# A four-model graph network on one core: first GCN layer read linearly, POOL's index passes reordered, some normalisation work moved between engines

## The chip, the cores and the metric

The kernel runs on one core of one Trainium2 chip. The metric is the device time of one execution in microseconds (us), lower is better. In the text TensorE's rows are called PE, those of its weight loads PEld, VectorE is DVE, ScalarE is ACT, GpSimd is POOL, and SP is the engine that issues the direct DMAs.

## The reference

There are N = 50000 nodes with 128 features and E = 12500 edges, sorted by destination. Four graph models run in turn, each as x = layernorm(x + model(x)):

```python
x = layernorm(x + GCN(x))    # 3 layers, self loops, norm = dinv[src]*dinv[dst]
x = layernorm(x + GAT(x))    # 4 heads of 64, self loops, segment softmax
x = layernorm(x + MPN(x))    # 4 rounds: state += relu(segsum(relu(state@Wm+bm)[src])@Wu+bu)
x = layernorm(x + GINE(x))   # relu(h[src]+edge_attr), segment sum, two batch norms over all nodes
```

In the GCN, `dinv` is 1/sqrt(1 + number of incoming edges). A node that no edge points at has dinv = 1 and gets no messages, only its own self loop.

## The kernel before

**Two kinds of rows.** Most nodes have no incoming edge. Their rows go through all models with nothing but dense work: 98 *dense groups* of 512 nodes (the last of 336). The 12500 edges, padded to 12800, form 25 *edge groups* of 512 slots. The last slot of a run of edges with the same destination stands for that node, and its value through each layer is kept in DRAM tables (`gcn_table`, `gat_table`, `mpn_table`, `x3_table`) of 2 x 12800 rows: the first half holds the values of destination nodes by slot, the second half those of each edge's source node as if it had no incoming edges. A gather with `idx` picks, for each edge, the source's row from the first half if the source has a slot and from the second half if not.

**The stages.** Setup until 150 us makes weights, flags and index columns. Then one block holds the middle part with these phases:

- `src` (25 groups): the rows of the edges' sources go through the dense chain, and each stage's result is stored into the second halves of the tables. The gather of the input rows is a POOL indirect DMA (L1158, called at L1351) into one of US = 4 buffers; the group ends with `norm3` and its store L1220. Its first store is L1204.
- `place` (L1323): 100 indirect DMAs write each destination's slot number to `node_slot`. `look`: 100 more (L1158, `pos<-node_slot,src_i`) read it for each edge's source. From `node_slot` DVE also makes the mask L1864, which zeroes rows of destination nodes in the dense part (`inv3`, L1144).
- `fetch own`: 100 gathers of the destinations' input rows, which ACT scales by dinv (L1692) and SP stores.
- `gcn`: three layers of 25 groups. For each, four POOL gathers by `idx`, transposes (L719), a segmented scan and an addition on DVE, a product (L736), then `bias` on DVE (L1795), for layers 0 and 1 a Relu on ACT (L1705), for the last layer a residual and a layer norm. A layer's gathers wait until the whole layer before it is stored. Layer 0 also waits for all `src` input rows, all own rows and all look-ups.
- `gat`: 25 groups, UA = 3 in flight; `mpn`: four rounds of 25; `gine`: 25.
- `dense` (98 groups, UD = 7 in flight): runs beside all of these, with no order towards the edges except the mask. Its last step for a group is `gram`, eight PE records at L1490.

**Normalisation.** A layer norm of one group is: `res` on DVE (an addition, then four bn_stats L1123 and four bn_aggr L1128), `std` on ACT (L1135), `inv` on DVE (reciprocal L1141, shift L1146), `norm` on ACT (four ACTIVATEs, L1153). In the dense part and `src` there are three per group; after the second, POOL adds a vector (`gain`, L1361 and L1354).

**The order of the work.** Each engine runs one fixed list. `timetable` (L54 to L111) makes the lists when the program is built: it plays through the work with a cost in us per step, a `lag` for a DMA's landing, a rank (lowest first among what is ready) and seven PSUM banks. Each `add(key, engine, us, rank, *after, lag, fills, empties)` from L866 on is one step. The first 39 dense groups have ranks from 2000 on, below everything; the others have ranks that spread over `gat`, `mpn` and `gine`. At run time an engine waits at the head of its list, whatever stands behind.

After the middle part (2902 us) come the batch norm statistics, two passes of a small MLP, and the last normalisation with the stores of the output. The change doesn't touch their code.

## Time and profile before

| | |
|---|---|
| device time, median of 3 runs | 3889.31 us |
| lowest and highest | 3882.12 and 3897.00 us |
| the profiled execution | 3890.96 us, span 3889.3 us |
| mean granted TensorE clock | 0.871 |
| busy, share of the span | PE 73%, PEld 52%, DVE 61%, ACT 64%, POOL 49% |
| instructions | 54783 |
| DMA | 558 MB, 143 GB/s on average |

The span runs from the first to the last instruction of the profiled execution. An engine's busy share is an average over stages that differ much, so the profile is read stage by stage. The chain of work that ended last has only two pieces (the last scatter of the output), so it says nothing of the middle part, and the stages are read from tables by stretch and from timelines.

### The profile page before, as it was taken

How to read it: one execution, taken by the hardware profiler on the slowest of the kernel's cores; microseconds unless marked ns; L12 is line 12 of the kernel's file. 1: busy time of each engine (PE TensorE's matmuls, PEld its weight loads, DVE VectorE, ACT ScalarE, POOL GpSimd, SP SyncE). 2: the span in 40 equal slices, each digit the busy share in tenths (PEclk: the TensorE clock that was granted, in tenths of full speed). 3: DMA queues.
4: the chain of work that ended last, by engine and by line, in shares of the span. 5: the costliest groups of instructions: out<-in, count | busy, mean ns of one | idle time of the engine just before them, and what ended most of it. 6: DMA issues, size and time to landing. Idle time of an engine off the chain costs nothing. (4 is left out here: it accounts for less than half of the span.)

```text
span 3889.3 us, 54783 instructions
## 1 busy us (share of the span) xinstructions
PE 2845.4 (73%) x14557; PEld 2003.8 (52%) x14557; DVE 2373.7 (61%) x7905; ACT 2478.8 (64%) x5332; POOL 1921.1 (49%) x1984
## 2 busy tenths in 40 slices
PE   0476977988876877878889999977759999943310
PEld 0254755666755555555566667655544444423210
DVE  2653544578889777778777787778741111168741
ACT  0375878876654756656577777777726566679831
POOL 0387777366765654545266768670640000034476
PEclk9998988999986989888899999998969999965555
DMA  3222277476767212222156666663663343479740
GB/s 97 67 44 71 80 230 208 142 200 194 224 182 204 76 52 62 65 60 57 41 170 189 186 177 200 175 179 103 198 171 121 124 129 129 133 255 309 264 141 31
DMA packets 656286, 558.07 MB, mean 143 GB/s; under 512 B 60613, under 2 KB 525123, under 8 KB 655887
## 3 DMA queue, kind: packets, MB, share of 16 engines
q1 hardware_dynamic: 608034, 471.09, 39.9%
q0 software_dynamic: 48000, 84.01, 8.2%
q8 instruction: 110, 1.80, 0.2%
q14 instruction: 142, 1.16, 0.1%
HBM read 341.34 MB, written 221.49 MB: 145 GB/s over the span
## 5 line engine op out<-in xcount | busy, mean ns | idle before, releaser
L1158 POOL DMA_INDIRECT arena<-mpn_table,idx x400 | 433.7, 1084 | 148.5 <-issue 117.4
L1153 ACT ACTIVATE dense_x<-dense_rows,dense_shift,dense_rstd 128x128 f32<-128x128 f32 x1176 | 478.7, 484 | 21.5 <-DVE dense_shift L1146 20.9
L719 PE MATMUL bank<-ident,arena 128*128 128x128 f32 x1700 | 274.0, 300 | 219.7 <-DMA arena<-in_x,src_i 37.7
L719 PEld LDWEIGHTS bank<-ident,arena 128*128 128x128 f32 x1700 | 215.7, 155 | 299.7 <-issue 187.6
L2206 DVE BATCH_NORM_STATS2 ystat<-t 128x512 f32 (+2 forms) x123 | 85.2, 693 | 421.5 <-ACT t L2196 421.5
L1158 POOL DMA_INDIRECT arena<-gcn_table,idx x300 | 286.9, 956 | 106.2 <-issue 93.5
L725 PE MATMUL bank<-ident,t 128*128 128x128 f32 x492 | 118.8, 423 | 287.4 <-ACT t L2328 287.3
L1798 DVE TENSOR_TENSOR arena<-arena 128x512 f32<-128x512 f32 x350 | 268.6, 775 | 91.6 <-ACT arena L1632 72.1
L1626 ACT COPY arena<-bank 128x512 f32<-128x512 f32 x375 | 211.2, 581 | 171.1 <-PE bank L719 98.5
L1803 DVE TENSOR_TENSOR_SCAN arena<-arena 128x512 f32<-128x512 f32 x192 | 253.9, 1322 | 53.5 <-ACT arena L1730 33.8
L784 ACT ACTIVATE O<-t,shift,rstd 128x128 f32<-128x128 f32 x492 | 200.1, 480 | 121.8 <-POOL shift L771 121.7
L744 PE MATMUL bank<-t,V 128*128 128x512 f32 (+1 forms) x592 | 268.5, 600 | 7.3 <-ACT t L2187 7.2
L731 PE MATMUL bank<-bias,ones_bf 128*128 128x512 bf16 x519 | 207.6, 400 | 83.6 <-ACT arena L1626 22.5
L1123 DVE BATCH_NORM_STATS2 dense_st<-dense_rows 128x6 f32<-128x128 f32 x1176 | 256.5, 281 | 10.1
L2223 POOL TENSOR_TENSOR small<-small 128x1 f32<-128x1 f32 x1 | 0.6, 556 | 516.3 <-DVE small L2253 516.3
L725 PEld LDWEIGHTS bank<-ident,t 128*128 128x128 f32 x492 | 95.3, 220 | 311.0 <-ACT t L2328 174.3
L1626 ACT COPY dense_cols<-bank 128x512 f32<-128x512 f32 (+1 forms) x294 | 168.4, 580 | 83.8 <-PE bank L719 81.4
L1361 POOL TENSOR_TENSOR dense_hidden<-dense_x,c_all 128x512 f32<-128x512 f32 x98 | 120.8, 1234 | 203.6 <-ACT dense_x L1153 202.6
L744 PE MATMUL bank<-dense_cols,Wg 128*128 128x512 f32 x392 | 201.1, 621 | 20.5 <-ACT dense_cols L1626 14.6
L1798 DVE TENSOR_TENSOR arena<-arena,bank 128x512 f32<-128x512 f32 x225 | 148.3, 678 | 83.1 <-PE bank L736 80.5
L767 POOL TENSOR_TENSOR rstd<-vpe,neg_half 128x4 f32<-128x4 f32 x123 | 124.5, 1012 | 146.1 <-DVE vpe L761 146.0
L1632 ACT ACTIVATE dense_hidden<-bank,cb 128x512 f32<-128x512 f32 x196 | 133.1, 683 | 71.1 <-PE bank L744 69.7
(268 smaller groups left out, 7958.1 us busy)
## 6 DMA issues: line engine op xcount, KB each, us to landing
arena<-keep_row SPq DMA_DIRECT2D x225, 256.0 KB, 4.7
mpn_table<-arena SPq DMA_DIRECT2D x150, 256.0 KB, 3.4
gcn_table<-arena SPq DMA_DIRECT2D x125, 256.0 KB, 2.9
y_cols<-t SPq DMA_DIRECT2D x122, 256.0 KB, 2.1
t<-y_cols SPq DMA_DIRECT2D x122, 256.0 KB, 4.2
arena<-mpn_table SPq DMA_DIRECT2D x100, 256.0 KB, 3.2
dense_rows<-in_x SPq DMA_DIRECT2D x97, 256.0 KB, 3.3
x_nodes<-dense_x SPq DMA_DIRECT2D x97, 256.0 KB, 3.7
```

Source lines behind the costliest of these rows:

```text
L719: ins = nc.tensor.transpose(bank[:, j * P:(j + 1) * P], src[0:P, j, :], ident[0:P, 0:P])
L725: ins = nc.tensor.transpose(bank[0:P, j * D:(j + 1) * D], cols[:, j * P:(j + 1) * P], ident[:, :])
L731: nc.tensor.matmul(bank[0:P, 0:J * D].rearrange("p (j d) -> p j d", j=J), ones_bf[:, 0:P], bias3[:, row, :].unsqueeze(1).to_broadcast([128 ...
L744: ins = nc.tensor.matmul(bank[:, 0:C], w, cols[:, 0:C], start=(i == 0), stop=(i == len(parts) - 1))
L784: ins = nc.scalar.activation(dst[0:P, j, :], src[0:P, j, :], ACTF.Identity, bias=shift[u][0:P, j:j + 1], scale=rstd[u][0:P, j:j + 1])
L1123: ins = nc.vector.bn_stats(st[:, j, :], rows_[0:P, j, :])
L1153: ins = nc.scalar.activation(to[0:P, j, :], rows_[0:P, j, :], ACTF.Identity, bias=shift[:, j:j + 1], scale=rstd[:, j:j + 1])
L1158: return nc.gpsimd.indirect_dma_start(out=to, out_offset=None, in_=frm, in_offset=bass.IndirectOffsetOnAxis(ap=index, axis=0))
L1626: nc.scalar.copy(to, psum[b][:, 0:to.shape[1]]).then_inc(S(f"drained{b}"), 1)
L1632: nc.scalar.activation(to, psum[b][:, 0:to.shape[1]], ACTF.Relu, bias=bias).then_inc(S(f"drained{b}"), 1)
L1798: return nc.vector.tensor_tensor(out_, in0, in1, op)
L1803: return nc.vector.tensor_tensor_scan(summed(to), d0, d1, start, op0, op1)
```

## The change

Layer 0 of the GCN no longer gathers by `idx`. Its source rows are gathered from the input by POOL in a phase of their own (`fetch src`, three buffers), stored to the second half of `gcn_table[0]`, loaded from there both by the `src` chain (an SP load in place of its gather) and by layer 0 (an SP load of 512 rows), and scaled on ACT by the source's dinv. To have that, `node_slot` gets two columns, slot and dinv, so that a look-up of 8 bytes brings both; the look-ups have a semaphore for each of three groups in turn. Ranks on POOL are now: source gathers, placing, own gathers, look-ups. `place` waits for dinv, so it comes after it.

In GCN layers 0 and 1 the tables hold values scaled differently: the bias is added in the product's PSUM bank by four matmuls with one input row (sqrt of the degree times the bias) and ACT's Relu reads the bank and scales by dinv squared; DVE's `bias` goes. In `src`, `norm1` and `norm3` are four DVE scalings each instead of four ACTIVATEs. In the attention groups and in dense groups from 24 on, the second residual has mean zero, since the projection's weights and bias are centred in the setup; so POOL squares it, DVE sums the squares, and `inv` is the reciprocal alone. The costs of DMA landings in the timetable are raised. Its core:

```diff
-        node_slot = dram("node_slot", [N])
+        root_row = dram("root_row", [EP])
+        node_slot = dram("node_slot", [N, 2])
@@ setup, on DVE
+                    ch.after(nc.vector.tensor_reduce(centre[:, 0:2], fcw[:, :, :], AX.X, ALU.add))
+                    ch.after(nc.vector.tensor_reduce(centre[:, 2:3], rows[:, slot_fc, :], AX.X, ALU.add))
+                    ch.after(nc.vector.tensor_scalar(centre[:, :], centre[:, :], 1.0 / D, None, ALU.mult))
+                    for c in range(2):
+                        nc.vector.tensor_scalar(fcw[:, c, :], fcw[:, c, :], centre[:, c:c + 1], None, ALU.subtract)
+                    ch.after(nc.vector.tensor_scalar(rows[:, slot_fc, :], rows[:, slot_fc, :], centre[:, 2:3], None, ALU.subtract))
@@ setup, the initial table
-                    nc.vector.memset(none[:, :], -1.0).then_inc(S("none_ok"), 1)
+                    ch.after(nc.vector.memset(none[:, :, :], -1.0))
+                    nc.vector.memset(none[:, :, 1], 1.0).then_inc(S("none_ok"), 1)
@@ timetable (every lag of 2.5 becomes 3.6, of 2.0 becomes 3.5)
+        BY_SQUARES = NG // 4
+            squared = tag == 2 and phase == "dense" and k >= BY_SQUARES
+            if squared:
+                add((phase, "sq2", k), "POOL", 1.3, -6, (phase, "res2", k))
+                add((phase, "var2", k), "DVE", 0.75, rank, (phase, "sq2", k))
-            add((s, "gath", k), "POOL", 5.0, -2 if k < US else 400 + k, (s, "norm3", k - US), lag=2.0)
-            add((s, "xst", k), "SP", 0.4, rank, (s, "gath", k), lag=2.5)
+            add((s, "load", k), "SP", 0.4, rank - 9, (s, "norm3", k - US), ("fetch", "srcst", k), lag=3.6)
-            add((s, "norm1", k), "ACT", 1.7, rank, (s, "inv1", k))
+            add((s, "norm1", k), "DVE", 1.2, rank, (s, "inv1", k))
-            add(("place", "put", k), "POOL", 5.0, -1, lag=2.5)
-            add(("fetch", "look", k), "POOL", 5.0, 0, ("once", "placed", 0), lag=2.0)
-            add(("fetch", "own", k), "POOL", 5.0, 500 + k, ("fetch", "store", k - UF), lag=2.0)
+            add(("fetch", "src", k), "POOL", 5.0, -4, ("fetch", "srcst", k - UF), lag=3.5)
+            add(("fetch", "srcst", k), "SP", 0.4, 0, ("fetch", "src", k), lag=3.6)
+            add(("place", "put", k), "POOL", 5.0, -3, ("once", "dinv", 0), lag=3.6)
+            add(("fetch", "look", k), "POOL", 5.0, 1000 + k, ("once", "placed", 0), lag=3.5)
+            add(("fetch", "own", k), "POOL", 5.0, 10 * k + 5, ("fetch", "store", k - UF), lag=3.5)
+            if i == 0:
+                add((g, "scale", e), "ACT", 1.8, rank, (g, "load", e), ("fetch", "look", e))
+            else:
+                add((g, "gath", e), "POOL", 5.0, rank, (g, "T", e - U_), *whole, lag=3.5)
-            add((g, "prod", e), "PE", 0.9, rank, (g, "sum", e), fills=1)
-            add((g, "bias", e), "DVE", 1.4, rank, (g, "prod", e), (g, "store", e - U_), empties=["prod"])
+            add((g, "prod", e), "PE", 0.9 if final else 1.8, rank, (g, "sum", e), fills=1)
+                add((g, "relu", e), "ACT", 1.7, rank, (g, "prod", e), (g, "store", e - U_), empties=["prod"])
-            add((a_, "res", k), "DVE", 2.45, rank, (a_, "gp", k), empties=["gp"])
+            add((a_, "res", k), "DVE", 0.75, rank, (a_, "gp", k), empties=["gp"])
+            add((a_, "sq", k), "POOL", 1.3, rank, (a_, "res", k))
+            add((a_, "var", k), "DVE", 0.75, rank, (a_, "sq", k))
@@ helpers
+            def squares(pool, rows_, to):
+                nc.gpsimd.tensor_tensor(to, rows_, rows_, ALU.mult).then_inc(S("squared"), 1)
+            def mean_square(dve, key, n, L, u, P, J, squares_):
+                _, mv, _, _, _ = norm_small(L, u, P, J)
+                dve.wait_ge(S("squared"), n)
+                nc.vector.tensor_reduce(mv[:, :, 1], squares_[0:P, 0:J, :], AX.X, ALU.add).then_inc(S("variance"), 1)
+            def scaled_rows(act, n, L, u, P, J, rows_, to):
...
+                    ins = nc.scalar.activation(to[0:P, j, :], rows_[0:P, j, :], ACTF.Copy, scale=rstd[:, j:j + 1])
@@ gcn on SP, layers 0 and 1
+                                sp.dma_start(nm(gG[u]), slot_rows(gcn_table[0], k, 1)).then_inc(S(f"edge_in{u}"), 16)
+                                sp.dma_start(gX0[u][0:1, 0:GC], root_row[k * GC:(k + 1) * GC].rearrange("(o w) -> o w", o=1)).then_inc(S(f"edge_in{u}"), 16)
@@ gcn on POOL
-                        if k == 0 and i == 0:
+                        if k == 0:
                             pool.wait_ge(S("idx_ok"), 1)
-                            own_stored_all(pool)
-                            for u_ in range(min(US, EG)):
-                                pool.wait_ge(S(f"src_kept{u_}"), 16 * len(range(u_, EG, US)))
@@ gcn on PE
+                            if i < 2:
+                                for j in range(4):
+                                    ins = nc.tensor.matmul(psum[b][:, j * D:(j + 1) * D], gX0[u][0:1, j * 128:(j + 1) * 128],
+                                                           (rowb0, rowb1)[i][0:1, :], start=False, stop=True, skip_group_check=True)
@@ gcn on ACT
+                            for j in range(4):
+                                ins = nc.scalar.activation(nm(gG[u])[:, j, :], nm(gG[u])[:, j, :], ACTF.Copy,
+                                                           scale=found[:, 4 * k + j, 1:2])
@@ src on DVE, norm1 and norm3
+                                for j in range(4):
+                                    ins = nc.vector.tensor_scalar(nm(sX[u])[:, j, :], nm(sG[u])[:, j, :], mv[:, j, 0:1], rstd[:, j:j + 1],
+                                                                  ALU.subtract, ALU.mult)
```

## Rows read from the trace of the kernel before

**Rows 1.** By stage: stretch, length, busy us by engine, clock, DMA share, GB/s.

```profile
150.80:949.00 798.20, 638.29 (x3769) 479.44 (x3769) 434.50 (x1932) 597.70 (x1440) 542.44 (x552) 0.92 0.52 147
949.00:1101.00 152.00, 130.87 (x881) 105.59 (x880) 124.35 (x410) 104.10 (x271) 103.27 (x108) 0.98 0.71 205
1101.00:1263.00 162.00, 102.20 (x515) 86.53 (x515) 142.75 (x504) 64.61 (x164) 99.80 (x103) 0.70 0.67 190
1263.00:1969.00 706.00, 573.76 (x2799) 399.75 (x2797) 541.00 (x1332) 455.81 (x852) 334.82 (x294) 0.87 0.21 59
1969.00:2481.00 512.00, 470.75 (x2867) 353.22 (x2868) 391.13 (x1165) 388.48 (x840) 362.79 (x329) 0.99 0.66 192
2481.00:2742.00 261.00, 202.19 (x1086) 143.45 (x1084) 210.46 (x744) 190.97 (x443) 118.55 (x110) 0.92 0.46 134
2742.00:2902.00 160.00, 110.65 (x645) 92.70 (x645) 97.74 (x240) 83.72 (x222) 105.14 (x106) 0.81 0.76 215
```

**Rows 2.** Groups of POOL's index work: busy, mean ns, idle before.

```profile
L1323 POOL DMA_INDIRECT node_slot<-slot_f,dst_s x100 | 97.8, 978 | 29.1 <-issue 29.1
L1158 POOL DMA_INDIRECT arena<-gcn_table,idx x300 | 286.9, 956 | 106.2 <-issue 93.5 <-PE bank L719 7.7 <-DMA gcn_table<-arena 4.6
L1361 POOL TENSOR_TENSOR dense_hidden<-dense_x,c_all 128x512 f32<-128x512 f32 x97 | 119.7, 1234 | 203.6 <-ACT dense_x L1153 202.6
```

**Rows 3.** Timeline of POOL: start, length, instruction, idle before, releaser.

```profile
310.26 0.97 POOL L1323 DMA_INDIRECT node_slot<-slot_f,dst_s  x1 [0.30 <-issue]
...
798.95 0.97 POOL L1158 DMA_INDIRECT arena<-gcn_table,idx  x1 [7.18 <-issue]
...
943.34 1.18 POOL L1361 TENSOR_TENSOR dense_hidden<-dense_x,c_all 128x512 f32<-128x512 f32 x1 [10.74 <-ACT dense_x L1153]
949.08 0.97 POOL L1158 DMA_INDIRECT arena<-gcn_table,idx  x1 [4.56 <-DMA gcn_table<-arena]
```

**Rows 4.** Timeline of the SP queue, first store and last stores of source groups.

```profile
464.32 0.39 SPq L1204 DMA_DIRECT2D gcn_table<-arena  x1
...
893.62 0.36 SPq L1220 DMA_DIRECT2D x_table<-arena  x1
```

**Rows 5.** Timeline of DVE at the mask of the dense rows.

```profile
325.26 0.86 DVE L1864 TENSOR_SCALAR nmask<-bank 128x392 f32<-128x392 f32 x1 [40.20 <-PE bank L1520]
```

**Rows 6.** Stretches of rows 1, only the Gram matmuls L1490, eight a dense group.

```profile
150.80:949.00 798.20, 29.27 (x208) 26.75 (x208) 0.92 0.52 147
...
1263.00:1969.00 706.00, 22.43 (x136) 19.92 (x136) 0.87 0.21 59
```

**Rows 7.** Busy time in a stretch with little but dense work.

```profile
330.00:450.00 120.00, 112.62 (x683) 84.66 (x681) 66.66 (x334) 101.64 (x237) 91.12 (x95) 0.99 0.26 72
```

**Rows 8.** The Gram matmuls of that stretch.

```profile
L1490 PE MATMUL bank<-dense_x 128*128 128x129 f32 x104 | 14.2, 278 | 1.2 <-ACT dense_x L1153 1.1
```

**Rows 9.** Groups of instructions whose kind is removed, added or moved.

```profile
L1123 DVE BATCH_NORM_STATS2 dense_st<-dense_rows 128x6 f32<-128x128 f32 x1164 | 253.9, 281 | 10.0
L1128 DVE BATCH_NORM_AGGREGATE dense_mv<-dense_st 128x2 f32<-128x6 f32 x1164 | 111.3, 158 | 43.9 <-issue 1.2 <-DVE dense_st L1123 0.5
L1795 DVE SCALAR_TENSOR_TENSOR arena<-bank,dinv,rowb 128x128 f32<-128x128 f32 x200 | 55.6, 341 | 15.7 <-PE bank L736 15.3 <-issue 0.3
L1153 ACT ACTIVATE arena<-arena,src_shift,src_rstd 128x128 f32<-128x128 f32 x300 | 122.1, 483 | 2.6 <-DVE src_shift L1146 2.3
L1692 ACT ACTIVATE own_scaled<-own_rows,dinv 128x128 f32<-128x128 f32 x100 | 31.8, 390 | 10.7 <-DMA own_rows<-in_x,dst_g 10.7
L1411 POOL TENSOR_TENSOR arena<-arena 128x512 f32<-128x512 f32 x25 | 35.9, 1437 | 0.6 <-DVE arena L1798 0.6
```

**Rows 10.** Timeline of DVE in the setup: a scaling and a reduction.

```profile
2.26 0.23 DVE L325 TENSOR_SCALAR ident<-iota_f 128x128 f32<-128x128 f32 x1
...
35.58 0.69 DVE L330 TENSOR_REDUCE att<-attp 128x8 f32<-128x512 f32 x1
```

**Rows 11.** Who waited for whom in the attention stage: us in total, times, longest.

```profile
POOL arena L1158 <- ACT arena L1153: 102.6, 18, 11.2
```

More of the change, by code:

```diff
@@ L966, in build @@
             else:
-                add((g, "norm", e), "ACT", 1.7, rank, (g, "bias", e))
-            add((g, "store", e), "SP", 0.4, rank, (g, "norm", e), lag=2.5)
+                add((g, "relu", e), "ACT", 1.7, rank, (g, "prod", e), (g, "store", e - U_), empties=["prod"])
+            add((g, "store", e), "SP", 0.4, rank, (g, "norm" if final else "relu", e), lag=3.6)
         for k in range(EG):
@@ L972, in build @@
             whole = [("gcn", "store", e_) for e_ in range(2 * EG, GE)] + src_done
[L973 to L975 removed]
+            add((a_, "load", k), "SP", 0.4, rank, (a_, "gp", k - U_), *(whole if k < U_ else []), lag=3.6)
+            add((a_, "gath", k), "POOL", 5.0, rank, (a_, "head1", k - U_), *whole, lag=3.5)
+            add((a_, "own", k), "POOL", 5.0, rank, (a_, "norm", k - U_), *whole, lag=3.5)
             add((a_, "T", k), "PE", 0.9, rank, (a_, "gath", k), (a_, "own", k), fills=2)
@@ L1056, in build @@
                 phase, step, k = key
-                if step in names and not (phase == "mpn" and step == "state" and k < ME - EG):
+                if step in names and not (phase == "mpn" and step == "state" and k < ME - EG) and not (phase == "gat" and step == "res" or phase == "dense" and step == "res2" and k >= BY_SQUARES):
                     n += 1
                     turn[key] = n
+        centred = {key for key in order["DVE"] if key[0] == "src" and key[1] in ("inv1", "inv3")}
+        centred |= {key for key in order["DVE"] if key[0] == "gat" and key[1] in ("var", "inv") or
+                   key[0] == "dense" and key[1] in ("var2", "inv2") and key[2] >= BY_SQUARES}
+        for first in ("res1", "inv1"):
+            names = {"res1": ("res1", "res2", "res3", "res", "state"), "inv1": ("inv1", "inv2", "inv3", "inv")}[first]
+            own = [key for key in order["DVE"] if key in turn and key[1] in names and key not in centred]
+            for n, key in enumerate(own):
+                turn[key + ("uncentred",)] = n + 1
+        src_norms = [key for key in order["DVE"] if key[0] == "src" and key[1][0:4] == "norm"]
+        turn.update({key: n + 1 for n, key in enumerate(src_norms)})
+        squared_turn = {key: n + 1 for n, key in enumerate([key for key in order["POOL"] if key[1] in ("sq2", "sq")])}
         for phase, step, engine in (("mpn", "sum", "DVE"), ("mpn", "shift", "DVE"), ("mpn", "state", "DVE"), ("gcn", "res", "DVE")):
```

285 lines of the change are left out of this document (182 added, 103 removed).

## The prediction, made before the change was run

> **What bounds the kernel now.** I began with the table by stage [rows 1]. The kernel's middle part, from 151 to 2902 us, is the one that the change touches. TensorE is busy for 81% of it (2229 of 2751 us), DVE for 71%, ACT for 69% and POOL for 61%, so no engine bounds it as a whole: the chain of edge stages sets its length, and dense groups fill the engines beside it. The reader should see which stage has which limit. Before 949 us TensorE is 80% busy and its clock is at 0.92; from 1969 to 2481 us it is 92% busy. From 1101 to 1263 us DVE is 88% busy and the clock falls to 0.70.
>
> Then I followed POOL, which issues the indirect DMAs one after another. A gather or scatter takes 0.96 to 0.98 us and 0.3 us passes before the next [rows 2], so one per 1.25 to 1.28 us. Four passes of 100 each (gather source rows, place slots, look slots up, gather own rows) plus the first GCN layer's 100 gathers all stand on this one queue. The placing ends at 310 us, layer 0 starts at 799 us and layer 1 at 949 us [rows 3]. Before layer 0 every source row must be in the table, and a source group's buffer is freed only when that group's whole chain is done, because its gather fills that buffer. The 21 groups after the first four take from 464 to 894 us [rows 4], 20.5 us each. That is the bound of this stage: POOL has the gathers to issue and waits for buffers. While the placing ran, DVE stood still for 40.2 us waiting for the mask [rows 5], with no source group to work on and all seven dense buffers full.
>
> **The change part by part.** The durations are of the profiled execution, 3891.0 us (span 3889.3), which is 1.7 us above the median of the runs, 3889.3.
>
> *Layer 0 without gathers.* It reads the source rows linearly and scales them by a looked-up factor, so 100 POOL gathers go (125 us of queue) and so does the barrier on all tables ahead of it. Source rows come through three buffers of their own; the chain loads them by SP. POOL's queue until layer 1 becomes: 300 gathers at 1.25 us = 375, 100 placings at 1.28 = 128, 25 source gains and some 20 dense gains at about 1.4 us = 63, together 566 us. From 151 us this ends at 717. I add 15 us for stores that a buffer waits for. Then the last group must land, be scaled, summed, multiplied and stored before layer 1 can gather; at the present boundary between layers 0 and 1 this costs 10.7 + 1.2 + 4.6 = 17 us [rows 3]. Layer 1 starts at about 749 instead of 949: **-200 us**. The source chain must be done by then as well. It now starts at once and has 598 us; at the present 20.5 us a group it needs 512. It leaves 86 us of slack.
>
> *What must be made up.* Of dense groups 26 were done at 949 us (208 Gram matmuls, eight a group [rows 6]). The mask now follows all 25 source gathers and the placing: 151 + 125 + 128 + gains, so about 430 us instead of 325, and until then only seven dense groups can be in flight. A dense group costs TensorE about 10 us: 112.6 us of busy time [rows 7] held 13 last steps [rows 8], but seven of these groups had been largely done before, so I count 11 whole ones. Work of the stage now: 638 us of TensorE busy [rows 1] plus 27 us of new bias matmuls (below). In 598 us at 88% busy, between the 80% of this stage and the 94% of [rows 7], it can do 526 us. So 139 us, some 14 dense groups, move behind 749 us. Later idle TensorE time is 60 us in layer 2, 132 in the attention stage, 59 in the last message round and 49 in the last edge stage [rows 1]; I take half of the 139 us as hidden there, **+70 us** (ends: 0 and +139).
>
> *Source normalisation on DVE.* 200 ACTIVATEs of 483 ns leave ACT [rows 9], 97 us; as many DVE scalings of 0.23 us [rows 10] come, 46 us, in a stage where DVE is 54% busy: 0. The scaling in layer 0 gives ACT back 100 x 0.39 = 39 us: 0, as ACT was at 75% here.
>
> The Trainium skill, SBUF — State Buffer, "SBUF: two separate sides", says that a DVE operation in a two-port mode locks POOL out, so that it cannot write DMA descriptors. By that rule the 200 scalings could each hold up one of POOL's indirect DMAs by their own length, 46 us in all. No row here has such a DVE operation beside a gather.
>
> *Bias in GCN layers 0 and 1 on TensorE.* DVE loses 200 instructions of 341 ns [rows 9], 68 us; TensorE gains 200 short matmuls. No row shows one with a single input row. From below they cost 0, from above what a full one does: the Gram matmuls have 14.2 us of busy time for 104 records [rows 8], 0.137 us each, and two records an instruction, so 400 x 0.137 = 55 us in both layers. I take the upper end, since output of the same size leaves the array; 27 us is counted above. The other 27 fall in layer 1, where POOL issues for 125 of 152 us and TensorE idles for 21: 0 to +27, and I take 0, as POOL's queue is nearer to the bound.
>
> *Squares on POOL instead of moments.* In 74 dense and 25 attention groups DVE drops four moment and four aggregation instructions, 4 x 0.281 + 4 x 0.158 = 1.76 us [rows 9], plus the shift, 0.2 us, and gets a reduction of 0.69 us [rows 10]: -1.27 us a group. In the attention stage a group takes 706 / 25 = 28.2 us, and 0.7 dense groups (17 in all [rows 6]) go beside it: 1.27 x 1.7 = 2.2 us less DVE each, 54 us if DVE set the pace. It is 77% busy, so it does so in part only. Against it stands the longer way to the norm, for which POOL already waits 102.6 us [rows 11] ahead of own gathers: one POOL square of 1.23 to 1.44 us [rows 2, 9] and two more hand-overs, behind gathers of up to 5 us. Ends -54 and +40; I take **-15 us**.
>
> The Trainium skill, GPSIMD Engine Reference, "Engine selection", sends two-input elementwise work to VectorE, as POOL is about twice as slow. The trace agrees: 1.44 us on POOL [rows 9] against the 0.69 us of a DVE pass [rows 10]. By this rule alone the trade of 1.96 us of DVE time for 0.69 plus 1.4 would be a small loss of 0.1 us a group, 10 us.
>
> *Setup.* Six small DVE instructions in the weights' block, about 1.5 us, **+1.5 us**; the doubled initial table is stored beside other waits: 0. The landing times in the timetable move only the order; I price that at 0, ends -30 and +60, by nothing better than that the one wait of [rows 5] cost 40 us.
>
> Sum: -200 + 70 - 15 + 1.5 = -143.5, so 3891.0 - 143.5 = 3747.5; against the median 3889.3, **3746 us**. As a check: the middle part would be 2607 us with 2229 + 55 us of TensorE work, 88% busy, below the 92% that one stage holds for 512 us.
>
> **The rivals.**
> 1. *The backlog is paid in full.* TensorE becomes the bound after 749 us: all 139 us and the 27 us of layer 1 count and the attention stage gains nothing: -200 + 139 + 27 + 1.5 = -32.5, so 3857 us. For it: 92% busy in the first rounds. Against: 300 us of idle time elsewhere.
> 2. *The source chain becomes the bound.* With more than 24 us a group it ends after 749. At 27 us, which more DMA traffic could bring (DMA is 52% busy in this stage [rows 1] and the same bytes move in three quarters of the time), it ends at 841, -92 us later: 3746 + 92 less 40 of backlog done meanwhile = 3798 us. Against: it is unhindered by dense work until 430 us.
> 3. *Each new DVE scaling holds up POOL's next indirect DMA* by its own 0.23 us, 200 times on the queue that sets layer 1: 3746 + 46 = 3792 us. Nothing in the rows speaks for it or against it.
> 4. *All gaps fill.* The backlog hides wholly and DVE pace counts in full: -200 - 54 + 1.5 = -252, 3637 us.
> 5. *The overlap does not come.* An in-order wait in the new order (SP or DVE behind the mask, or the own gathers behind their stores) gives back what was won: about 3889 us.
> 6. *Slower: squares at the head of POOL's queue.* A POOL instruction that waits for a dense result has waited 203.6 / 97 = 2.1 us on average [rows 2]. With 1.3 us of its own a square would then cost 3.4 us of the queue, 99 of them 337 us. In the attention stage and the message rounds gathers stand behind it. It undoes the 143.5 us once 43% of that is on the path; at 60% it gives 3746 + 202 = 3948 us. Against it: the idle time in front of such instructions is mostly time in which no gather was ready.
>
> **How the numbers follow.** Forecast 0.48 (3690 to 3800), rival 1: 0.17, rival 2: 0.07, rival 3: 0.05, rival 4: 0.08, rival 5: 0.06, rival 6: 0.09. About 0.5%, 19 us, is what a measurement here can tell from no change. Faster is the sum of the forecast and rivals 1 to 4, 0.85; same 0.06; slower 0.09. The range leaves out rivals 5 and 6 and ends at 3860, and reaches down to 3640, next to rival 4.
>
> **What would show it.** Right: no gathers by idx before layer 1; its first one near 749 us; the mask near 430 us; about 12 dense groups out by then (96 Gram matmuls); the attention stage of some 690 us, with the last message round and the last edge stage fuller on TensorE; clock above 0.871. Wrong: a source chain that ends after 749 us; the indirect DMAs of POOL longer than 0.98 us in that stage; idle time of POOL in front of the squares far over 2 us each; the attention stage longer than 706 us.

## The result, and the profile after

The changed kernel takes 3820.8 us (median of 4 runs, 3817.6 to 3823.3) against 3885.7 for the kernel before on the same chip: ratio 0.983, 95% interval 0.980 to 0.986. It is faster by 65 us (1.7%), where 143 were forecast. The two profiled executions have spans of 3889.3 and 3816.0 us, 73.3 apart; the accounts below are made against these.

The stages of the changed kernel, in the form of [rows 1] (stretch, length, then busy us of PE, PEld, DVE, ACT and POOL, clock, DMA share, GB/s). In order: all until layer 1, layer 1, layer 2, attention, three message rounds, the last round, the edge stage:

```profile
153.50:773.40 619.90, 526.01 (x3139) 398.95 (x3140) 372.15 (x1534) 428.40 (x1060) 436.48 (x440) 0.94 0.67 189
773.40:932.00 158.60, 157.15 (x1132) 133.43 (x1131) 105.53 (x335) 104.72 (x283) 105.18 (x109) 1.00 0.72 202
932.00:1145.20 213.20, 147.84 (x859) 114.86 (x857) 173.27 (x613) 112.08 (x276) 109.39 (x113) 0.90 0.56 156
1145.20:1858.40 713.20, 585.99 (x3012) 418.06 (x3013) 562.62 (x1108) 481.65 (x944) 389.37 (x343) 0.90 0.22 63
1858.40:2389.90 531.50, 494.15 (x3020) 367.70 (x3018) 397.55 (x1012) 395.98 (x881) 394.63 (x359) 0.99 0.63 184
2389.90:2652.60 262.70, 207.24 (x1127) 148.99 (x1126) 208.68 (x682) 193.28 (x462) 138.50 (x125) 0.91 0.48 136
2652.60:2832.40 179.80, 116.20 (x677) 95.11 (x675) 95.18 (x206) 85.86 (x231) 108.97 (x112) 0.78 0.70 194
```

Beside [rows 1], layer 1 starts at 773 instead of 949 us, and then every later stage is longer, by 7, 51, 7, 20, 1 and 20 us (with the stages of the kernel before cut at 949.1, 1100.8, 1262.8, 1969.0, 2481.0, 2742.4 and 2902.6 us). Of 176 us won before layer 1, 105 are given back after it. Layer 1 is the one stage with no room on TensorE (157.15 of 158.60 us).

The Gram matmuls L1573, eight records a dense group, until layer 1, in layer 1, in layer 2, and in the attention stage (compare [rows 6]):

```profile
153.50:773.40 619.90, 14.46 (x104) 12.76 (x104) 0.94 0.67 189
773.40:932.00 158.60, 9.62 (x72) 8.82 (x72) 1.00 0.72 202
932.00:1145.20 213.20, 7.14 (x48) 6.35 (x48) 0.90 0.56 156
1145.20:1858.40 713.20, 24.76 (x176) 22.85 (x176) 0.90 0.22 63
```

So 13 dense groups are done at layer 1 where 26 were, and 9, 6 and 22 follow, where 7, 2 and 17 did. The timeline of POOL around the start of layer 1 and of DVE at the mask (compare [rows 3, 5]):

```profile
735.31 0.94 POOL L1215 DMA_INDIRECT found<-node_slot,src_i  x1 [0.30 <-issue]
767.39 1.18 POOL L1444 TENSOR_TENSOR dense_hidden<-dense_x,c_all 128x512 f32<-128x512 f32 x1 [31.14 <-ACT dense_x L1202]
773.35 0.96 POOL L1215 DMA_INDIRECT arena<-gcn_table,idx  x1 [4.79 <-issue]
...
464.32 0.86 DVE L1990 TENSOR_SCALAR nmask<-bank 128x392 f32<-128x392 f32 x1 [16.74 <-PE bank L1607]
```

The last look-up goes out at 735 us and layer 1 starts 38 us later: the queue is as long as forecast (732), the tail behind it twice as long (17). Six groups of layer 0 are not yet stored when the last look-up goes out. The last of these stores is issued 3.4 us before layer 1's first gather:

```profile
769.90 0.36 SPq L1327 DMA_DIRECT2D gcn_table<-arena  x1
```

The groups of the new instructions (busy, mean ns, idle before and what ended it):

```profile
L1969 DVE TENSOR_SCALAR arena<-arena,src_mv,src_rstd 128x128 f32<-128x128 f32 x200 | 63.3, 390 | 1.7
L1630 PE MATMUL bank<-rowb,arena 1*128 1x128 f32 x400 | 60.4, 292 | 0.0
L1169 POOL TENSOR_TENSOR dense_hidden<-dense_rows 128x512 f32<-128x512 f32 (+1 forms) x74 | 79.7, 1081 | 165.2 <-DVE dense_rows L1911 164.5
L1175 DVE TENSOR_REDUCE dense_mv<-dense_hidden 128x4 f32<-128x512 f32 (+1 forms) x74 | 49.5, 672 | 26.0 <-POOL dense_hidden L1169 26.0
L1215 POOL DMA_INDIRECT own_rows<-in_x,dst_g x100 | 96.7, 967 | 56.1 <-issue 29.3 <-DMA gcn_table<-own_scaled 26.8
L1215 POOL DMA_INDIRECT arena<-gat_table,idx_own x100 | 108.2, 1082 | 106.8 <-ACT arena L1211 79.4 <-issue 27.0
```

### The profile page after: what moved, and what is told of

Same layout as the page of the kernel before. It is cut to its first block and busy times, and to the rows that moved or that the text cites. A ratio compares the mean times of both kernels' runs of the same rounds, so it can differ in the third digit from the quotient of the medians.

```text
span 3816.0 us, 54739 instructions
## 1 busy us (share of the span) xinstructions
PE 2850.5 (75%) x14958; PEld 2019.6 (53%) x14958; DVE 2349.3 (62%) x7073; ACT 2394.2 (63%) x5237; POOL 1936.1 (51%) x1983
## 5 line engine op out<-in xcount | busy, mean ns | idle before, releaser
L1202 ACT ACTIVATE dense_x<-dense_rows,dense_shift,dense_rstd 128x128 f32<-128x128 f32 x880 | 359.8, 486 | 23.2 <-DVE dense_shift L1195 20.5
L1911 DVE TENSOR_TENSOR arena<-arena 128x512 f32<-128x512 f32 x350 | 282.3, 813 | 89.6 <-ACT arena L1727 52.5
L1916 DVE TENSOR_TENSOR_SCAN arena<-arena 128x512 f32<-128x512 f32 x192 | 267.1, 1391 | 27.7 <-ACT arena L1727 20.2
L742 PE MATMUL bank<-bias,ones_bf 128*128 128x512 bf16 (+1 forms) x519 | 204.7, 394 | 77.8 <-ACT dense_cols L1727 19.6
L1215 POOL DMA_INDIRECT arena<-gcn_table,idx x200 | 190.5, 953 | 100.6 <-issue 60.3
L1721 ACT COPY dense_cols<-bank 128x512 f32<-128x512 f32 x294 | 167.7, 582 | 89.6 <-PE bank L730 89.0
L755 PE MATMUL bank<-dense_cols,Wg 128*128 128x512 f32 (+1 forms) x392 | 201.6, 623 | 11.6 <-ACT dense_cols L1721 9.8
L1159 DVE BATCH_NORM_STATS2 dense_st<-dense_rows 128x6 f32<-128x128 f32 x880 | 191.9, 281 | 7.6
L1916 DVE TENSOR_TENSOR_SCAN arena<-arena,bank 128x512 f32<-128x512 f32 x96 | 122.2, 1273 | 108.8 <-PE bank L730 108.3
L755 PE MATMUL bank<-t,V1n 128*128 128x512 f32 x392 | 177.4, 595 | 0.0
```

What stands on the lines that cost most here:

```text
L742: nc.tensor.matmul(bank[0:P, 0:J * D].rearrange("p (j d) -> p j d", j=J), ones_bf[:, 0:P], bias3[:, row, :].unsqueeze(1).to_broadcast([128 ...
L755: ins = nc.tensor.matmul(bank[:, 0:C], w, cols[:, 0:C], start=(i == 0), stop=(i == len(parts) - 1))
L1159: ins = nc.vector.bn_stats(st[:, j, :], rows_[0:P, j, :])
L1202: ins = nc.scalar.activation(to[0:P, j, :], rows_[0:P, j, :], ACTF.Identity, bias=shift[:, j:j + 1], scale=rstd[:, j:j + 1])
L1215: return nc.gpsimd.indirect_dma_start(out=to, out_offset=None, in_=frm, in_offset=bass.IndirectOffsetOnAxis(ap=index, axis=0))
L1721: nc.scalar.copy(to, psum[b][:, 0:to.shape[1]]).then_inc(S(f"drained{b}"), 1)
```

## The experiments

Two numbers are used for each kernel: when a stage starts (its first indirect DMA, or for the end of the middle part the first DVE instruction on the Gram matrix) and how many dense groups are done by then (Gram records, eight a group). The first four runs were to tell a paid backlog from a fixed price of the other parts.

**Layer 0's restructuring alone** (`layer0_only`). All other parts of the change undone:

```diff
-        BY_SQUARES = NG // 4
+        BY_SQUARES = NG
-                add((g, "relu", e), "ACT", 1.7, rank, (g, "prod", e), (g, "store", e - U_), empties=["prod"])
+                add((g, "norm", e), "ACT", 1.9, rank, (g, "bias", e))
-            add((a_, "sq", k), "POOL", 1.3, rank, (a_, "res", k))
-            add((s, "norm1", k), "DVE", 1.2, rank, (s, "inv1", k))
+            add((s, "norm1", k), "ACT", 1.7, rank, (s, "inv1", k))
```

> The changed kernel with everything but layer 0's restructuring undone: bias added on DVE again and the GCN rows scaled in place on ACT, moments of the squared sums back on DVE (dense groups and attention), source normalisations 1 and 3 back on ACT, the timetable's landing times as before. Theory (POOL's shorter chain is worth about 175 us and most of it is paid back by the dense groups put off): first source gather of layer 1 near 775 us, 12 to 14 dense groups behind at that point, time 3790 to 3850 us, ratio to the kernel before 0.975 to 0.99. Rival A (the bias matmuls and the squares are what eats the gain): 3750 to 3790 us, as 55 us of TensorE work and the POOL detour are gone. Rival B (the landing times or DVE's lighter load carry much of the measured gain): 3850 to 3890 us.

Measured: 4022 us, ratio 1.035 (1.033 to 1.037), slower than the kernel before. No theory had that. Layer 1 starts at 757 us, but the last edge stage takes 451 us in place of 160, with 22 dense groups in it.

**Bias on DVE again** (`bias_dve`), the second pair of lines above alone.

> The changed kernel with one part undone: in GCN layers 0 and 1 the bias comes on DVE again and ReLU with the scale reads SBUF. Theory: layer 1, in which TensorE is 99% busy, gets 20 to 27 us shorter, but DVE's 35 us more in it and its load in layer 2 give most back; total within 15 us of the changed kernel, to either side. Rival A (the bias matmuls cost their TensorE time on the path): 27 to 55 us faster than the changed kernel, 3765 to 3793 us.

Measured: 3787.5 us, ratio 0.974 (0.972 to 0.976), 33 us below the changed kernel. Layer 1 starts at 760 us. That is in rival A's range.

**26 dense groups fewer**, in both kernels, each of these groups only loaded and stored:

```diff
+        NW = NG - 26
-        for k in range(NG):
-            d, rank = "dense", 2000 + k if k < NG * 2 // 5 else GE + (k - NG * 2 // 5) * (EG + ME + EG // 2) / (NG - NG * 2 // 5)
+        for k in range(NW):
+            d, rank = "dense", 2000 + k if k < NW * 2 // 5 else GE + (k - NW * 2 // 5) * (EG + ME + EG // 2) / (NW - NW * 2 // 5)
```

> The kernel before, in which 26 of the 98 dense groups are only loaded and stored again, with no chain and no Gram matmuls (this part of the computation is left out), the ranks of the others spread as before. Measures what a dense group costs where all the others stay. Theory: layer 0 still ends near 949 us with 26 groups done, as POOL sets it; the 26 missing groups shorten only the rest, by 7 to 10 us each, so 3620 to 3700 us. Rival C (dense groups fit into gaps and cost little): above 3750 us.

> The changed kernel with the same 26 dense groups only loaded and stored (this part of the computation is left out). Theory (the gain of layer 0 is paid back through the dense groups that it puts off): with less dense work left for the stages behind, the gap to the kernel before with the same groups left out grows from 65 us to between 90 and 150 us, so 3500 to 3590 us. Rival A (a fixed price of bias matmuls, squares or landing times eats the gain): the gap stays at 50 to 80 us.

Measured: 3893.6 us (ratio 1.0005, 0.999 to 1.002) and 3648.4 us (0.938, 0.936 to 0.940). Both are above the ranges of the theory, (the first is in that of rival C), and the gap between them, 245 us, is outside those of the theory and of rival A. In the kernel before, 26 groups less save nothing: the third and the last message round and the edge stage, with two, no and no dense groups, still take 171, 181 and 169 us, so their length has a floor, and the earlier stages got more groups than before. In the changed kernel the same edit saves 172 us. A price of a dense group that holds everywhere does not exist; where the order puts it counts. These two runs alone did not decide between the theories.

The next four undid one part each, to find what the first run lost.

```diff
@@ lags_old: every lag of the steps
-lag=3.6
+lag=2.5
@@ moments_dense
-        BY_SQUARES = NG // 4
+        BY_SQUARES = NG
@@ gat_moments
-            add((a_, "res", k), "DVE", 0.75, rank, (a_, "gp", k), empties=["gp"])
-            add((a_, "sq", k), "POOL", 1.3, rank, (a_, "res", k))
-            add((a_, "var", k), "DVE", 0.75, rank, (a_, "sq", k))
+            add((a_, "res", k), "DVE", 2.45, rank, (a_, "gp", k), empties=["gp"])
@@ src_act (norm1 and norm3)
-            add((s, "norm1", k), "DVE", 1.2, rank, (s, "inv1", k))
+            add((s, "norm1", k), "ACT", 1.7, rank, (s, "inv1", k))
```

> The changed kernel with one part undone: the landing times in the timetable are the old ones (2.0 and 2.5 us in place of 3.5, 3.6 and 4.8). Theory now (the run with only layer 0's restructuring did 21 dense groups in the last edge stage, at 13.8 us each, because the plan thought the stages before shorter than they are and left the groups behind): this kernel too leaves 10 to 20 groups to the last edge stage, which takes 250 to 400 us in place of 180; total 3880 to 3980 us. Rival D (the groups were left over because DVE and ACT had more to do, and the landing times are harmless): 3800 to 3840 us, 6 to 8 groups in the last edge stage.

> The changed kernel with one part undone: all dense groups take the second normalisation's moments on DVE again, none has its squares on POOL. Theory (landing times place the groups; the squares only lighten DVE): layer 2, where DVE is the bound, and the attention stage get 10 to 40 us longer together; total 3820 to 3870 us. Rival D (DVE's load is what left the groups over): 3890 to 3960 us. Rival A (the detour over POOL lengthens the chain): 3780 to 3815 us.

> The changed kernel with one part undone: the attention stage takes its moments on DVE again, with no squares on POOL. Theory: 25 groups by 1.3 us of DVE are 32 us in a stage that DVE fills to 79%, so the attention stage 0 to 30 us longer, total 3815 to 3850 us. Rival A (the detour over POOL and the third engine in the chain cost more than DVE saves): 3790 to 3815 us.

> The changed kernel with one part undone: source normalisations 1 and 3 are on ACT again, 4 by 0.48 us in place of 4 by 0.39 us on DVE, plus the shift on DVE. Theory: layer 0 alone changes; the run with only layer 0's restructuring had 8 dense groups done at layer 1 where the changed kernel had 13, at 757 us in place of 773. If ACT's load is the reason, this kernel has 8 to 11 done, and the total is 3830 to 3870 us; if the landing times are (rival), 13 done at about 773 us and a total within 12 us of the changed kernel.

Measured: `lags_old` 3825 us (ratio 0.983), 4 us from the changed kernel and within the intervals, so no worth of the landing times shows and my theory of them fell. `moments_dense` 3952 (1.015) went to its rival D, `gat_moments` 3965 (1.018) was 115 us above all that I had written, `src_act` 3864 (0.993) is in its theory's range. Undoing the squares in the attention stage brings back some 1.3 us of DVE in each of 25 groups and costs 144 us, and not in the attention stage (697 us, shorter than before): the last edge stage takes 372 us. The queue of SP in that run, the loads of dense groups at the end:

```profile
2680.34 0.63 SPq L1246 DMA_DIRECT2D dense_rows<-in_x  x1
2727.66 0.63 SPq L1246 DMA_DIRECT2D dense_rows<-in_x  x1
2769.79 0.63 SPq L1246 DMA_DIRECT2D dense_rows<-in_x  x1
2809.46 0.62 SPq L1246 DMA_DIRECT2D dense_rows<-in_x  x1
2850.11 0.63 SPq L1246 DMA_DIRECT2D dense_rows<-in_x  x1
2890.54 0.63 SPq L1246 DMA_DIRECT2D dense_rows<-in_x  x1
2932.64 0.63 SPq L1246 DMA_DIRECT2D dense_rows<-in_x  x1
```

They come one at a time, 40 to 47 us apart, and each follows the store of the group before it. The stretch, as a whole:

```profile
2604.70:2976.20 371.50, 230.97 (x1115) 167.03 (x1115) 138.18 (x381) 153.84 (x385) 126.33 (x126) 0.72 0.37 104
```

TensorE is 62% busy at a clock of 0.72, all others less. In SP's list the last eight loads are of groups 45, 52, 59, 66, 73, 80, 87 and 94: every seventh, all of one buffer. Group 38 is the last one with a rank of the lowest class (2038), and it is in that buffer. As long as anything else is ready it is passed over, and the seven groups after it in the same buffer can't start before it ends. In the kernel before, 26 groups are done at layer 1 and this buffer is never far behind: the last 16 loads are of groups 80 to 97, nearly in order. With 13 done, group 38 starves; the last groups are then a chain with nothing beside it. `layer0_only` has two such buffers, and a load every 21 us.

To test this, the boundary of the lowest class was moved, and nothing else:

```diff
-            d, rank = "dense", 2000 + k if k < NG * 2 // 5 else GE + (k - NG * 2 // 5) * (EG + ME + EG // 2) / (NG - NG * 2 // 5)
+            d, rank = "dense", 2000 + k if k < 27 else GE + (k - 27) * (EG + ME + EG // 2) / (NG - 27)
```

> The changed kernel with the attention stage's moments back on DVE, and with 27 dense groups in place of 39 at the lowest rank (2000 and up). New theory S (one of the seven dense buffers starves: group 38 stands last in rank, so groups 45, 52, 59 and on behind it in the same buffer start late, and the last six to eight of them run one after the other at about 41 us each): with group 38 out of the lowest class the chain at the end goes, loads of dense groups end before 2700 us, the last edge stage takes 160 to 190 us in place of 372, total 3815 to 3860 us in place of 3965. Rival (DVE's added load as such costs the 144 us): 3930 us or more.

> Layer 0's restructuring alone, with 27 dense groups in place of 39 at the lowest rank. Theory S: the chain of starved groups goes, the last edge stage takes 150 to 200 us in place of 450, total 3860 to 3910 us in place of 4022, so layer 0's restructuring alone is worth between 30 us and nothing: its dense groups are put off, and the stages behind take them at their full price. Rival (without the other parts of the change the later stages cannot take the groups at all): 3970 us or more.

> The changed kernel with 27 dense groups in place of 39 at the lowest rank, nothing else. Theory S: in the changed kernel the starved buffer just catches up before the last edge stage ends, so little is left to gain, 3795 to 3830 us. Rival: if the starved buffer also costs the changed kernel much of its forecast gain, 3740 to 3790 us.

> The kernel before with 27 dense groups in place of 39 at the lowest rank. A control for what a new order of the dense groups does by itself. Theory S: no buffer starves in the kernel before, as 26 groups are done at layer 1; here more groups are drawn into layer 0 (32 in place of 26 done at layer 1, which then starts some 80 us later) and fewer are left for the message rounds; 3860 to 3910 us. Rival (any new order moves the time by 100 us and more, so the comparisons above tell nothing): under 3800 or over 3980 us.

Measured: `gat_moments_27` 3799.7 us (ratio 0.976, 0.973 to 0.978), 165 us less than with 39 and 15 below its range; `layer0_only_27` 3865.2 (0.993, 0.990 to 0.995), 157 less; `after_27` 3796.1 (0.974, 0.971 to 0.977), 25 less than the changed kernel (36 by the ratios); `before_27` 3945.0 (1.013, 1.011 to 1.015). The starved buffer is shown: its loads now end at 2643 us in `gat_moments_27`, and the last edge stage takes 169 us. It also cost the changed kernel something, within what theory S expected at its lower end. `before_27` came out 52 us slower, outside what I wrote: 32 groups are drawn in before layer 1, which starts at 1039 us. The control says that the order alone is worth 1%, so parts can be compared only without the starved buffer, and a difference of 1% or less may be order too.

`layer0_only_27` is the cleanest view of the backlog. Three message rounds, and the last one:

```profile
1760.90:2417.40 656.50, 605.50 (x3631) 452.12 (x3631) 478.22 (x1595) 500.42 (x1099) 366.45 (x340) 0.97 0.56 159
2417.40:2732.20 314.80, 260.72 (x1455) 188.45 (x1455) 243.48 (x932) 244.27 (x572) 124.57 (x117) 0.94 0.43 121
```

Their Gram matmuls (L1569):

```profile
1760.90:2417.40 656.50, 44.99 (x328) 41.33 (x328) 0.97 0.56 159
2417.40:2732.20 314.80, 18.81 (x128) 16.38 (x128) 0.94 0.43 121
```

Layer 1 starts 191 us earlier than in the kernel before, with 8 groups done in place of 26. The middle part ends at 2884 us, 19 earlier. So 172 us were given back for 18 groups, **9.6 us each**, against 9.9 of TensorE's time that I had counted for one. The kernel before has 39 groups in the lowest class, though. The stretches from layer 1 to the end of the middle part of four kernels that all have 27 there, `before_27`, `layer0_only_27`, `after_27` and `src_act_27`:

```profile
1038.60:2954.40 1915.80, 1517.18 (x8315) 1128.80 (x8313) 1456.22 (x4122) 1228.40 (x2625) 1102.27 (x1040) 0.88 0.49 140
757.90:2884.00 2126.10, 1766.75 (x9916) 1317.09 (x9914) 1627.34 (x4988) 1452.12 (x3177) 1128.31 (x1066) 0.91 0.47 132
774.30:2817.80 2043.50, 1719.17 (x9818) 1284.62 (x9816) 1537.99 (x3951) 1375.48 (x3071) 1238.98 (x1159) 0.92 0.48 136
762.70:2810.50 2047.80, 1736.87 (x10039) 1299.49 (x10037) 1565.86 (x4064) 1402.93 (x3147) 1247.72 (x1162) 0.93 0.48 137
```

The first two have 66 and 90 groups left at layer 1: 210 us for 24 groups, 8.8 us each. The last two have 85 and 89 left, and 4 us for four groups is far from a full price. So nearly the full price is what layer 0's restructuring paid; it is not a constant of the kernel. The rounds have 57 groups here and 40 in the kernel before (29 and 11), and take 971 us in place of 773; TensorE is 92% busy in the first three, the same share as in [rows 1].

The last six runs asked what each other part is worth without the starved buffer, and whether an order can do better.

```diff
@@ hold_27: in the changed kernel, 27 groups in the lowest class
-            add((d, "xT", k), "PE", 0.45, rank, (d, "load", k), fills=1)
+            add((d, "xT", k), "PE", 0.45, rank, (d, "load", k), *([("gcn", "res", GE - 5)] if 26 <= k < 39 else []), fills=1)
@@ best_15: bias on DVE, 15 groups in the lowest class, squares from group 12 on
-        BY_SQUARES = NG // 4
+        BY_SQUARES = NG // 8
```

`bias_27`, `moments_dense_27` and `src_act_27` are the edits above with 27 groups in the lowest class, `best_13` is the bias on DVE with 13.

> The changed kernel with 27 groups at the lowest rank and the bias on DVE again in GCN layers 0 and 1. To be set against the changed kernel with 27, 3796 us. Theory (the bias matmuls take TensorE time that the path pays, half or more of their 55 to 60 us): 25 to 40 us faster, 3756 to 3771 us. Rival (undoing them helped only by giving the starved buffer another order): 3785 to 3810 us.

> The changed kernel with 27 groups at the lowest rank and all dense moments on DVE again, to be set against 3796 us. With 39 groups at the lowest rank this edit cost 131 us. Theory (those were the starved buffer's): 3796 to 3825 us here. Rival (74 groups by 1.3 us of DVE are really on the path, about 95 us): 3860 to 3900 us.

> The changed kernel with 27 groups at the lowest rank and source normalisations 1 and 3 on ACT again, to be set against 3796 us. Theory (three dense groups fewer are done at layer 1, each worth about 11 us later): 3820 to 3845 us. Rival (the 43 us that this edit cost before were order alone): 3785 to 3810 us.

> The changed kernel with 27 groups at the lowest rank, and in the written-out order no dense group from 26 to 38 starts before the third-last residual of layer 2. Theory (dense work is conserved: what layer 2 does not do, the stages behind do at about 11 us a group): layer 2 takes 170 to 185 us in place of 209, two to five groups fewer are done at the attention stage, and the total stays within 20 us of 3796. Rival (dense groups cost layer 2 more than they cost elsewhere, so holding them back gains): 3755 to 3775 us.

> The changed kernel with the bias on DVE again in GCN layers 0 and 1, 15 dense groups in place of 39 at the lowest rank, and squares on POOL for 86 dense groups in place of 74. Theory (the work is conserved and only moves between stages, the 12 more groups of squares are worth 0.5 us each): within 15 us of the run with the bias on DVE and 27 groups at the lowest rank (3765 us), 3750 to 3780. Rival (an order that takes the groups in the attention stage, rather than at the end, wins most of the rest): under 3745 us.

> The changed kernel with the bias on DVE again in GCN layers 0 and 1 and 13 dense groups in place of 39 at the lowest rank, squares as in the changed kernel. Theory: 3750 to 3785 us, no buffer starves. Rival: under 3745 us.

| kernel | us | ratio to before, 95% interval | beside | worth of the part, by ratios |
|---|---|---|---|---|
| `after_27` | 3796.1 | 0.974 (0.971 to 0.977) | | |
| `bias_27` | 3764.8 | 0.968 (0.965 to 0.972) | `after_27` | bias matmuls cost 0.5%, 21 us |
| `moments_dense_27` | 3832.5 | 0.985 (0.981 to 0.989) | `after_27` | squares of dense groups gain 1.1%, 44 us |
| `gat_moments_27` | 3799.7 | 0.976 (0.973 to 0.978) | `after_27` | squares of attention 0.2%, within the intervals |
| `src_act_27` | 3798.8 | 0.977 (0.973 to 0.980) | `after_27` | source norms 0.3%, within the intervals |
| `hold_27` | 3792.9 | 0.976 (0.972 to 0.979) | `after_27` | none |
| `best_15` | 3746.8 | 0.963 (0.960 to 0.967) | `bias_27` | order and 12 more groups of squares together gain 0.5%, 20 us |
| `best_13` | 3770.4 | 0.971 (0.968 to 0.975) | `bias_27` | none |

The medians give 31 us for the bias matmuls and 36 for the squares; with 39 groups in the lowest class the bias matmuls cost 33. `src_act_27` went to its rival: the 43 us that this part seemed to be worth were order. `moments_dense_27` fell between its two theories, near the first. Of the 33 us by which its middle part is longer, 27 are in layer 2 (237 us in place of 209, at a clock of 0.79 in place of 0.84). Yet 1.1% is no more than the 1.3% that an order alone did in `before_27`, so the worth of the squares is likely and not shown beyond doubt. In `hold_27` layer 2 takes 195 us in place of 209, where 170 to 185 were expected, and completes one group in place of five; the total is the same. The work is moved, not saved. `best_15` is the fastest kernel here and takes 2.0% less than the changed one by the ratios; it came out 3 us below the 3750 that I gave as the end of the theory's range.

The timelines of POOL ahead of layer 1 tell where the bias matmuls cost. In `bias_27`:

```profile
723.64 0.94 POOL L1216 DMA_INDIRECT found<-node_slot,src_i  x1 [0.30 <-issue]
738.68 1.19 POOL L1442 TENSOR_TENSOR dense_hidden<-dense_x,c_all 128x512 f32<-128x512 f32 x1 [14.10 <-ACT dense_x L1203]
756.78 0.97 POOL L1216 DMA_INDIRECT arena<-gcn_table,idx  x1 [16.91 <-issue]
```

Layer 1 starts at 757 us in place of 774 in `after_27`, and layer 1 itself takes 152 us in place of 160. All four runs with the bias on DVE and 39 or 27 groups in the lowest class start layer 1 at 757 to 760 us, all runs with the matmuls at 763 to 779.

## Why the prediction was right in direction and twice too high

**Layer 0 without gathers: -200, measured -176.** The mechanism held: no gather by `idx` before layer 1, 300 gathers and 100 placings at 1.24 to 1.30 us each on POOL, waits for own stores 27 us in place of 15, the last look-up at 735 (732 forecast). The tail, 17 us, was mis-sized: 38. Without the bias matmuls layer 1 starts 13 to 18 us earlier: the last look-up goes out at 724 in place of 734 (`bias_27` beside `after_27`) and the tail is 33. I had taken the tail from the boundary of two layers [rows 3], where one group's chain has the engines nearly alone; here the last groups pass between dense work on a TensorE that is 85% busy. The mask comes at 464 us, 34 later than forecast: the placing ends at 438, and 26 us pass from there to the mask, where 14 did before [rows 3, 5].

**The backlog: +70, half of 139. This step failed.** The count was right (13 groups put off, 14 forecast; 13 done at layer 1, 12 forecast). The half was wrong: later idle time of TensorE did not hide it. After layer 1, 105 us are given back where 70 less the 15 of the squares, 55, were forecast. With layer 0's restructuring alone it is nearly the full price, 8.8 to 9.6 us a group. I had counted the later idle time of TensorE (300 us) as room. It isn't: in layer 2 DVE is 88% busy [rows 1] and a dense group brings DVE work too, in the message rounds TensorE is at 92% already, and the rest of the idle time stands, as I read it, where the edge chain waits for itself; no run tests that. `hold_27` shows that keeping dense work out of one stage only sends it on. So the gap of 70 us between the forecast (-143.5) and the spans (-73.3) is 51 us after layer 1 (backlog, squares and bias matmuls together) and 23 us at the start of layer 1, less 3 us after the middle part. The 105 us are a net sum: with the 36 to 44 us of the dense groups' squares, which the forecast had at nothing, some 145 us would have been given back for 13 groups. That is an estimate.

**Bias matmuls: 0 in layer 1, 27 in layer 0.** The price of one was right (60.4 us of busy time for 400 records, 0.151 each, forecast 0.137), what it costs the time was not: 21 to 33 us in all, where the forecast had only half of layer 0's 27 as part of the backlog. I took POOL's queue as the bound of layer 1. TensorE was, at 99%.

**Squares: -15 in the attention stage, nothing elsewhere.** DVE saves what was forecast (0.672 us for a reduction, forecast 0.69). In the attention stage undoing it costs 4 us by the medians and 7 by the ratios, within the intervals; in the 74 dense groups, where I gave it nothing, 36 to 44. The attention stage takes 713 us in place of the 690 forecast, and is longer than the 706 that I had named as a sign of a wrong forecast; it holds 22 dense groups and not 17.

**Source normalisation on DVE: 0, measured 3 us of gain by the medians and 12 by the ratios,** within the intervals, though a scaling takes 0.39 us on average and not 0.23: I had priced an instruction with two scalars per partition by one with a constant. DVE had the room. **Landing times: 0,** measured 4 us, within the intervals. **Setup: +1.5,** layer 0's first gather comes 2.7 us later.

**The rivals.** Rival 1, full payment, had the mechanism that came nearest, and gave 3857. It was too high by 36 us. Part of that is luck: it had layer 1 start 23 us too early, and 166 us given back where 105 were; the squares of the dense groups, which it put at nothing, are 36 to 44 of these 61. Rival 2: x_table's last store of a source group is at 619 us, so the source chain isn't the bound. (Its sum has a slip: 25 groups of 27 us from 151 us on end at 826 us and not at 841, so it should have given 3783.) Rival 6: a square of the dense groups does wait 2.2 us on POOL and runs 1.08, 3.3 us of the queue where 3.4 were priced, but POOL waited for the norm ahead of own gathers 79 us in place of 103 [rows 11], so no loss by it shows.

Rival 3: POOL's indirect DMAs beside the 200 scalings take 0.964 and 0.967 us, as without them [rows 2]. The Trainium skill, SBUF — State Buffer, "SBUF: two separate sides", lets a DVE operation in a two-port mode lock POOL out; the indirect DMAs of this trace show no sign of it with these scalings: between 186 and 619 us the 74 that overlap one take 0.98 us on average, and so do the 212 that don't. What the trace does show is the hold the other way round, between a scaling and an elementwise instruction of POOL:

```profile
431.68 2.48 DVE L1969 TENSOR_SCALAR arena<-arena,src_mv,src_rstd 128x128 f32<-128x128 f32 x4
431.99 1.30 POOL L1432 TENSOR_TENSOR arena<-arena,c_all 128x512 f32<-128x512 f32 x1
443.82 1.10 DVE L1969 TENSOR_SCALAR arena<-arena,src_mv,src_rstd 128x128 f32<-128x128 f32 x4
L1969 DVE TENSOR_SCALAR arena<-arena,src_mv,src_rstd x200: 315/343/1907, 186.7 to 618.2; 128x128 f32<-128x128 f32 x100
```

Four scalings take 2.48 us where a POOL addition runs and 1.10 where none does. Seven of the 200 overlap such an addition; each ended 0.1 us after it, and four of them lasted 1.26 to 1.91 us, against a median of 0.343 (the last line gives shortest, median and longest in ns). It is rare here, and makes some 0.03 us of the distance between the median and the mean of 0.39.

The Trainium skill, GPSIMD Engine Reference, "Engine selection", sends two-input elementwise work away from POOL. By that rule the squares would be a small loss; the measurement speaks against it for this kernel, 36 to 44 us of gain in the dense groups. A square takes 1.08 us on POOL. The forecast set POOL's product beside the 0.69 us of a reduction; a DVE operation on two tensors of that size (L1911) takes 0.81 us here, so a two-input operation is slower on POOL, as the Trainium skill has it. But POOL is 51% busy, and DVE gives up 1.96 us of work for 0.67.

**What stays open.** The parts don't add up. From `layer0_only_27` to `after_27` is 1.9%; the parts, undone one at a time, make 1.1% together (1.1 + 0.2 + 0.3 - 0.5). The landing times were tried only with 39 groups in the lowest class. A new order alone moved the kernel before by 1.3%, so the remainder may be order; this wasn't settled. Why four groups more left at layer 1 cost 4 us in `src_act_27` and about 9 each in `layer0_only_27` wasn't traced either. Nor were the 25 to 36 us that the changed kernel gains with 27 in the lowest class traced to one wait.

## What to carry to other kernels

When a stage is made shorter, count what was done beside it, and price it at up to the full rate of the busiest engine, unless a later stage has room on every engine that this work needs. Idle time of one engine is not room. In a ring of buffers, an item with the lowest rank holds up all items behind it in the same buffer: a rank that works while the filler is ahead of its time can leave a serial chain at the end once it is not, and small edits elsewhere then seem to cost 100 us and more. Before trusting the price of such an edit, look at the last loads of the filler, and repeat the comparison with another order.

## What was not expected of the hardware

A matmul with one input row costs as much as a full one: 0.151 us of busy time a record, against 0.140 for a Gram matmul in the same trace (110.1 us for 784), and weight loads of 50.5 us for 400 beside it. A DVE scaling of 128 x 128 with two scalars per partition takes 0.34 us (median), against 0.23 for the one instruction with a constant [rows 10], and waits for the end of a POOL addition that runs beside it (above). A POOL square takes 1.08 us on average, against 1.44 for the product of [rows 9]; the medians are 1.05 and 1.28 us, so part of the difference is a few long ones. The granted clock, a mean over stretches at its two levels (1.2 and 2.4 GHz), is at 0.72 in the last edge stage of `gat_moments` with its serial chain, where TensorE is 62% busy, and in layer 2 of `bias_27`, where one dense group is completed, at 0.73 (TensorE 60% busy), against 0.90 in layer 2 of the changed kernel with six (69% busy).
